# Moving the second tile's routing and first products behind the first tile's input, and both multiplications of some chunks into the next step

### What is the reference?

```python
def ffn(x, gw, uw, dw):
    return silu(x @ gw.T) * (x @ uw.T) @ dw.T
def moe(x):                                  # probs = softmax(x @ gate_w.T), top 2, normalised: comb
    return ffn(x, *shared) + sum(ffn(x, *expert[e]) * comb[:, e] for e in range(8))
def layer(x):                                # two of these, one after the other
    u, v = split(layernorm(x) * g + b) @ W_in.T + b_in
    h = sigmoid(u_t) * tanh(v_t + h @ W_h.T + b_h) + (1 - sigmoid(u_t)) * h    # 1,024 steps
    return x + h @ W_out.T + b_out
x = x + 0.5 * moe(layernorm(x))
x = x + layer1(layer0(layernorm(x)))
x = x + 0.5 * moe(layernorm(x))
```

### What does the change do?

Tile 1's routing, from the table's `top_logit` on, no longer runs at 40 half slots behind the table, which was the end of window -1 and the begin of window 0. It is placed from half slot 10 of window 0 on, at three quarters of the table's spacing. Tile 1's products go to slots 15 to 55 in place of 12 to 53. A chunk whose last slot holds exactly three of its products counts as slow: both its multiplications stand in the next slot (halves 0 and 1) in place of half 1 of its own slot and half 0 of the next, and a later chunk that needs its buffers may begin only three slots behind. VectorE's preparation of constants (`scale_in`, `halve`, `biases`) is placed anew in window 0.

```diff
-SECOND_SPAN = (12, 54)
+SECOND_SPAN = (15, 56)
-SECOND_DELAY = 40
+SECOND_DELAY, SECOND_ROUTED = 40, 10
...
+        def second_at(at):
+            routing = AT_FFN["a"]["top_logit"]
+            return at + SECOND_DELAY if at < routing else HALVES + SECOND_ROUTED + (at - routing) * 3 // 4
+
         def ahead(win, k):
             for d in (1, 2):
-                at = k + (2 - d) * HALVES - (SECOND_DELAY if win.tile(d) == 1 else 0)
-                if win.active(d, TILES) and 0 <= at < HALVES:
-                    yield at, d
+                now = k + (2 - d) * HALVES
+                if win.active(d, TILES):
+                    for at in range(HALVES) if win.tile(d) == 1 else range(now, now + 1):
+                        if at < HALVES and (second_at(at) if win.tile(d) == 1 else at) == now:
+                            yield at, d
...
-        filled, made = {}, {}
+        filled, made, slow = {}, {}, set()
...
-                return chunk not in made or slot >= made[chunk] + (2 if begun else 3)
+                return chunk not in made or slot >= made[chunk] + (2 if begun and chunk not in slow else 3)
...
                     if unit[1] == 9:
-                        made[n * JOBS + unit[0]] = silu_slot([dealt.get((unit[0], u), slot) for u in range(4, 10)])
+                        slots = [dealt.get((unit[0], u), slot) for u in range(4, 10)]
+                        made[n * JOBS + unit[0]] = silu_slot(slots)
+                        if slots.count(slot) == EARLY:
+                            slow.add(n * JOBS + unit[0])
...
-                        multiplies[h].setdefault(put([(at + m, 1 - m)], MULTIPLY_NS), []).append((n, j))
+                        place = (at + 1, m) if n * JOBS + j in slow else (at + m, 1 - m)
+                        multiplies[h].setdefault(put([place], MULTIPLY_NS), []).append((n, j))
...
-                    if win.static == 0 and k == 3:
+                    if win.static == 0 and k == 5:
                         scale_in()
-                    if win.static == 0 and k == 12:
                         halve()
+                        for n in range(2):
+                            biases(0, n)
+                    if win.static == 0 and k == 9:
                         dve.wait_ge(consts_pool, 5)
-                        for n in range(8):
+                        for n in range(2, 8):
                             biases(0, n)
                         recurrent_low()
```

### What does the profiler show before the change?

The page is one execution under the profiler, slowest core; times in us unless marked ns, Lnnn a source line. Parts: engine busy times, 40 slices in busy tenths (PEclk is TensorE's granted clock), DMA queues, the critical chain, the costliest instruction groups (busy, mean ns, idle before and its releaser), DMA issues.

```text
span 929.2 us, 35091 instructions
## 1 busy us (share of the span) xinstructions
PE 884.6 (95%) x11640; PEld 736.7 (79%) x11640; DVE 785.3 (85%) x4962; ACT 537.5 (58%) x2919; POOL 242.5 (26%) x630
## 2 busy tenths in 40 slices
PE   5789999999999999999999999999999999799998
PEld 4667888888888787888888887878888888688787
DVE  4677888899998999899999999999989998788655
ACT  5334656566666666575656666665756565555433
POOL 4222124132322232231423232322323131210201
PEclk9889999999999999999999999999999999689899
DMA  8100000000000000000000000000000000000000
GB/s 229 32 4 2 6 2 4 4 3 2 9 2 8 3 7 3 2 9 2 9 2 9 2 9 3 8 2 5 6 3 8 3 6 2 5 2 3 7 2 7
DMA packets 12580, 10.13 MB, mean 11 GB/s; under 512 B 2064, under 2 KB 11632, under 8 KB 12400
## 3 DMA queue, kind: packets, MB, share of 16 engines
q1 hardware_dynamic: 12400, 7.89, 3.1%
HBM read 6.84 MB, written 1.05 MB: 8 GB/s over the span
## 4 chain that ended last, share of the span: by engine, by line
PE 83%; DVE 8%; issue 4%; ACT 2%; POOL 1%; DMA 0%; DVEq 0%; SPq 0%; ACTq 0%
PE gu L1204 33%; PE dn L1228 23%; PE zb L1250 22%; DVE hist L1071 5%; ACT feed L835 2%; PE zb L1130 1%; PE zb L1151 1%; DVE feed L1102 1%; PE zb L1133 1%; PE zb L1124 1%; DVE hidden L1022 1%; PE zb L1166 0%; DVE y L944 0%; PE zb L1161 0%; POOL rt_exps_a L682 0%
## 5 line engine op out<-in xcount | busy, mean ns | idle before, releaser
L835 ACT ACTIVATE feed<-zb 128x4 f32<-128x4 f32 x2048 | 286.3, 177 | 317.8 <-PE zb L1250 294.3
L1204 PE MATMUL gu<-xs,w_hi 128*128 128x256 f16 (+3 forms) x2052 | 422.2, 272 | 5.8 <-DVE w_lo L1013 4.0
L1071 DVE TENSOR_TENSOR_SCAN hist<-coef,feed 128x24 f16<-128x24 f32 x2048 | 321.1, 195 | 70.5 <-ACT feed L835 36.7
L1250 PEld LDWEIGHTS zb<-hist,wh_hi 128*128 128x128 f16 x4096 | 257.0, 96 | 145.0 <-DVE hist L1071 91.1
L1250 PE MATMUL zb<-hist,wh_hi 128*128 128x2 f16 x4096 | 342.8, 170 | 22.8 <-DVE hist L1071 18.8
L1228 PE MATMUL dn<-wd,hidden 128*128 128x128 f32 x1890 | 353.3, 288 | 0.2
L1204 PE MATMUL gu<-xs,w_lo 128*128 128x256 f16 (+3 forms) x1026 | 275.9, 271 | 0.0
L1250 PE MATMUL zb<-hist,wh_lo 128*128 128x2 f16 x2048 | 273.7, 164 | 0.0
L1228 PEld LDWEIGHTS dn<-wd,hidden 128*128 128x128 f32 x1890 | 269.9, 192 | 3.3 <-DVE hidden L1022 0.6
L1022 DVE SCALAR_TENSOR_TENSOR hidden<-gu,silu 128x128 f32<-128x128 f32 (+1 forms) x864 | 238.1, 276 | 20.6 <-ACT silu L841 15.0
L1102 DVE TENSOR_TENSOR feed<-hist 128x16 f32<-128x16 f16 (+1 forms) x1067 | 187.7, 176 | 30.4 <-DVE hist L1071 4.1
(11 more groups left out here) (130 smaller groups left out, 663.5 us busy)
## 6 DMA issues: line engine op xcount, KB each, us to landing
w<-expert_gate SPq DMA_DIRECT2D x3, 352.0 KB, 6.2
w<-expert_up SPq DMA_DIRECT2D x3, 352.0 KB, 7.1
x<-x SPq DMA_DIRECT2D x32, 32.0 KB, 2.1
wd<-expert_down SPq DMA_DIRECT2D x4, 256.0 KB, 6.4
out<-acc_b SPq DMA_DIRECT2D x32, 32.0 KB, 1.8
wd<-expert_down SPq DMA_DIRECT2D x2, 192.0 KB, 7.4
w<-expert_gate SPq DMA_DIRECT2D x2, 176.0 KB, 6.8
w<-expert_up SPq DMA_DIRECT2D x2, 176.0 KB, 6.4
```

The costliest lines, as they stand in the source:

```text
L835: act.activation(c_slots, z.unsqueeze(2).to_broadcast([P, SEQS, 2]), ACT.Tanh, scale=1.0 / Z_SCALE).then_inc(c_ready[l], 1)
L1071: dve.tensor_tensor_scan(out=hist[:, place(g, l):place(g, l) + STATE], data0=at_step(coef[l][d % 2], t), data1=feed[g % 2][:, l].rearrange ...
L1204: mm = pe.matmul(dst, part[g][:, r], src[:, low, c], start=(g == 0 and p == 0), stop=(p == last), skip_group_check=True)
L1250: mm = pe.matmul(z, wh16[w][:, l, :], hist[:, place(g - 1, l) + slot:place(g - 1, l) + STATE:SLOTS], start=False, stop=(n == 2), skip_grou ...
```

### How long did it take before?

| | before |
|---|---|
| time, median of 3 | 930.42 us (929.49 to 930.43) |
| profiled execution | 931.0 us, its span 929.2 us |
| mean granted TensorE clock | 0.976 of full |
| busy share PE / VectorE / ScalarE / GpSimd | 95% / 85% / 58% / 26% |
| chain that ended last | PE 83%, VectorE 8%, issue 4%, ScalarE 2%, GpSimd 1% |

### Did it help?

About level: a run takes 0.44% more time than it did.

The changed kernel takes 934.25 us (931.93 to 935.53) against 930.42 us before; the ratio is 1.0044, 95% interval 1.0032 to 1.0056. It is slower by 0.44%; 927.2 us had been forecast.

What follows compares the result with a forecast made beforehand. The prediction took the kernel around the change to be bound by tile 0's chain: expert products, statistics, input projection, first recurrence step. It summed 930.4 - 2.8 (start) - 0.4 (later multiplications) = 927.2 us, range 923.2 to 930.6.

Steps and rivals of the forecast that it cites:

- The rule is worth 0.4 us: In every window, the later multiplications cut TensorE's waits for the scan, 12.3 us in 760 us: 0.4 us gained.
- The rival named in the prediction: Every window: two multiplications in one step overload VectorE, scan waits grow by half, 6 us: 933.4 us; slower given 0.13.
- Tile 0's chain 2.0 us earlier without tile 1's softmax powers in front: Before the first step: with tile 1's routing and weight scaling behind, tile 0's statistics and projection run about 2.0 us earlier.
- First step 5.0 us earlier: Start of the recurrence: 2.0 us from the earlier chain, about 3.0 us from tile 1's first products no longer in front.
- 2.2 us come back and 2.8 us stay: Steps 15 to 55: about 28 put-off matmuls need 3.2 us, perhaps 1.0 hides, 2.2 comes back; net start gain 2.8.
- The two moves of the start: Before the first step: routing behind gives about 2.0 us, tile 1's first products moved about 3.0 more, some 5.0 together.

### Why was the prediction wrong?

The main cause of the slower time is the rule on slow chunks, the chunks whose last slot holds three of their products. The rule alone, on the kernel before, gives a ratio of 1.0046 (1.0033 to 1.0059); the whole change gives 1.0044 and the change without the rule 1.0016. The rule moves both multiplications of such a chunk into one step, whatever else VectorE has there. In four steps of every full window of 64 steps the pair stands beside a reciprocal and a gather (a down product added to its accumulator), beside a sum, beside a y1, or beside a gather alone; the gathers are put there by the planner's next choice. With the rule alone these steps grow by 1.05 us in all and the other sixty steps shrink by 0.67, so a window loses 0.38 us. In the step that grows most VectorE has no gap for 1.21 us, and TensorE is idle for 0.19 of them. With the multiplications of those four chunks put back the ratio is 1.0010 (1.0000 to 1.0019).

- **"The rule is worth 0.4 us": this step failed.** It was a small gain from TensorE's waits for the scan, 12.3 us in 760, and took no account of what the steps that receive the multiplications hold. The rule alone took 3.9 us more (934.06 against 930.13), and those waits became 19.3 us, 7.0 more. They are no measure of the loss, though: with the pairs moved and later chunks allowed to begin as early as before, the kernel took 933.44 us, with 12.9 us of these waits and 4.0 us of waits for the multiplications.
- **The rival named in the prediction is what happened, in four steps of a window:** VectorE overloaded by two multiplications in one step, priced at 6 us and given the smaller chance. Its 933.4 us lies near the measured 934.25 in part by luck, since it kept the start's gain of 2.8 us, which is not there, and took 6 us where the rule alone cost 3.9.
- **Tile 0's chain 2.0 us earlier without tile 1's softmax powers in front: right.** GpSimd took up the variance 2.11 us earlier, 0.59 of it because the moments were ready earlier (35.48 against 36.07). The tanh started 2.63 us earlier.
- **First step 5.0 us earlier: wrong in size, 3.56.** Gate scaling and reciprocal were to take 1.2 us from the tanh's start. They took 3.45 (39.58 to 43.03), since the reciprocal stands on VectorE behind two routing steps that wait for the same softmax (1.98 and 0.45 us). With the products moved and the routing left in front they took 1.29. The softmax was moved out of GpSimd's way and into VectorE's.
- **2.2 us come back and 2.8 us stay: wrong.** Without the rule the first step was 3.27 us earlier, and step 60 was 0.50 us later than before; the ratio was 1.0016. The products were priced at the full clock. In the kernel before the granted clock was 0.50 from 38.01 to 44.83 us, all in front of the first step; in the changed kernel it was 0.50 from 37.48 to 47.72, and the first five steps ran at a mean of 0.54 (5.00 us in place of 3.84). The clock's lower level, which had been paid in front of the recurrence, was paid inside it. Steps 11 to 19, with 86 matmuls in place of 78, took 10.27 us in place of 8.40, TensorE all but full. Nor was the end of the moved products costed: with the products alone moved it crowds tile 2's first products into two steps, which take 1.0 us more.
- **The two moves of the start don't add up.** Routing and constants alone brought the first step 0.47 us forward and gave a ratio of 0.9986, products alone 3.19 us and 1.0012, both together 3.27 us and 1.0016.

Left open: how much of the rule's loss is the second multiplication and how much the gather that the planner then puts beside it (the two of the four steps without a gather grew by 0.19 us each); and why the kernel with the routing alone gains most of its 0.14% after step 60.

### What carries over to other kernels?

Before work is moved to another step, read from the trace what the receiving step holds on that engine: a mean wait over all windows says nothing of single steps that have no room left. Work put back off the path is taken off one in-order engine's queue and set on another's, so follow its waits on every engine that takes part in it. And price moved matmuls at the clock that they will meet: here it was 0.50 behind 8.36 us in which TensorE had been busy for 2.11.

### What did the runs show of the hardware?

- TensorE's clock around the first step of the changed kernel: TensorE was busy for 2.11 of the 8.36 us from 34.80 to 43.16, and the granted clock fell from 1.00 to 0.50 (1.2 of 2.4 GHz) at 37.48. From 43.16 on TensorE was busy for 4.27 of 4.56 us, and at 47.72 the clock was back at 1.00. A matmul of 256 columns started every 0.21 us at 0.50 and every 0.11 us at 1.00. The Trainium skill says on this, in "TensorE: Matmul & The Clock Gate", Part 1, that "the default state is throttled, and activity releases the throttle"; this trace agrees.
- While three copies of constants run on GpSimd, some of VectorE's instructions take six to eight times as long, in the kernel before as in the changed one (timeline of the kernel before):

```profile
52.86 4.28 POOL L640 COPY coef<-factors 128x1536 f32<-128x1536 f32 x3
53.03 1.31 DVE L1102 TENSOR_TENSOR feed<-hist 128x8 f32<-128x8 f16 x1
54.26 0.34 DVE L1041 SCALAR_TENSOR_TENSOR acc_a<-dn,comb_a,acc_a 128x128 f32<-128x128 f32 x1
54.52 1.26 DVE L1071 TENSOR_TENSOR_SCAN hist<-coef,feed 128x24 f16<-128x24 f32 x1
55.82 1.34 DVE L1102 TENSOR_TENSOR feed<-hist 128x8 f32<-128x8 f16 x1
```

The sum of eight elements a partition takes 1.31 us beside the copies and 0.17 elsewhere, the scan 1.26 and 0.21; the gather between, with an operand from PSUM, takes its usual time. The Trainium skill's "SBUF — State Buffer", section "SBUF: two separate sides", has an exclusive lock here, for a VectorE instruction with two SBUF inputs against a GpSimd one that reads SBUF; the trace agrees.
- The profiled executions of the two kernels with the routing moved and no rule on slow chunks differ from that of the kernel before in single steps by 0.1 to 0.3 us, in 20 of the 373 steps from 60 to 433 and in the same steps in both, though but for the first of these steps the order of work is the same. They gain 1.07 and 1.27 us on the kernel before in this stretch; the kernel with products alone moves by 0.1 us. With routing and constants alone, in each of the 20 the longer of the two steps has an 8 KB packet of instructions (DMA queue 14) that starts at most 1.8 us after the step does; of all 373 steps of the kernel before that holds for 62. That loading of instructions lengthens these steps is a lead which no run tests; the cause stays open.
